# The last tile's pair sums in float32 over two PSUM banks, in a CIN kernel on one core

### What does this kernel compute?

```python
B, F0, D, H = 1024, 39, 16, 128          # batch, fields, embedding, channels of each layer
def _cin_layer(X0, Xi, W, b):
    Wr = W.reshape(H, F0_, Fi)
    return jnp.einsum('hjk,bjd,bkd->bhd', Wr, X0, Xi) + b[None, :, None]
Xi = X0
for W, b in Ws:                          # three layers, float32
    Xi = _cin_layer(X0, Xi, W, b)
    res.append(Xi.sum(axis=2))
return jnp.concatenate(res, axis=1)
```

### Which lines change?

For tile 127 alone, `x2` is no longer split. `pair_sums_end` multiplies the float32 `x2` with a float32 block-diagonal copy of the fields, in two parts: fields 0 to 19 into the bank of `z`, the remaining 20 columns into the bank of `x1_ps`. ScalarE copies the first part and VectorE the second; `layer2` begins after the first and waits for the second at field 20. The block-diagonal copy `diag_end` lies in a free part of `xa[0]`: GpSimd clears it at the start of tile 124, and eight small DMAs fill it. GpSimd's subtraction `low_x2(126)` moves from the middle of tile 127 to behind its last additions. The six unread matmuls stay between the two pair sums.

```diff
--- before.py
+++ after.py
@@ -79,6 +79,9 @@
 LAST_STEP = NTILES - TILES
 
 
+HALF_J = 20
+
+
 PAIR_AT, SAVE_AT, SPLIT_AT, XN_AT = 4, 6, 6, 4
 R_FROM, R_CHUNKS = CHUNKS + 8, 6
 
@@ -176,6 +179,13 @@
         w0_b = out2[:, 0:ZT * HID].rearrange("p (g m) -> p g m", m=HID)
 
 
+        diag_end = xa[NSTEPS % 2][:, 0, 0:TILE_B * JX].rearrange("p (b j) -> p b j", j=JX)
+
+
+        end_a = z[:, 0:TILE_B * HALF_J].rearrange("p (b j) -> p b j", j=HALF_J)
+        end_b = x1_ps[:, 0:TILE_B * (JX - HALF_J)].rearrange("p (b j) -> p b j", j=JX - HALF_J)
+
+
         s_w0_in = sem("s_w0_in")
         s_consts = sem("s_consts")
         s_w1 = [sem(f"s_w1_{q}") for q in range(CHUNKS)]
@@ -223,6 +233,9 @@
         s_out1 = sem("s_out1")
         s_out2 = sem("s_out2")
         s_last = sem("s_last")
+        s_end_clear = sem("s_end_clear")
+        s_end = sem("s_end")
+        s_end_half = sem("s_end_half")
 
         block = ctx.enter_context(nc.Block())
 
@@ -293,6 +306,14 @@
                         sp.wait_ge(s_pair, TILES * g)
                     place_diag(g + 1)
 
+
+            last = NSTEPS - 1
+            sp.wait_ge(s_end_clear, 1)
+            sp.wait_ge(s_xn[last % 2], 16 * (last // 2 + 1))
+            for b in range(TILE_B):
+                rows = slice(b * EMB, (b + 1) * EMB)
+                sp.dma_start(diag_end[rows, b, :], xn[last % 2][rows, TILES - 1, :]).then_inc(s_end, 16)
+
             done = BATCH - GROUP_B
             sp.wait_ge(s_out2, NGROUPS - 1)
             sp.dma_start(out[2][:, 0:done], out2[:, 0:done]).then_inc(s_store, 16)
@@ -349,6 +370,14 @@
                     pe.wait_ge(s_out2, tile // GROUP_TILES)
                 split_matmul(pair_ps[:, :, :], x2_h[tile % 2][:, :], x2_l[tile % 2][:, :],
                              diag_h[par][:, t, :, :], diag_l[par][:, t, :, :], True, True).then_inc(s_pair, 1)
+
+            def pair_sums_end():
+                pe.wait_ge(s_end, 16 * TILE_B)
+                pe.wait_ge(s_x2, NTILES)
+                pe.wait_ge(s_out0, NSTEPS)
+                for part, js in ((end_a, slice(0, HALF_J)), (end_b, slice(HALF_J, JX))):
+                    pe.matmul(part[:, :, :], x2[(NTILES - 1) % 2][:, :], diag_end[:, :, js],
+                              start=True, stop=True).then_inc(s_pair, 1)
 
             def layer2(i, js):
                 if js.start == 0:
@@ -402,8 +431,10 @@
 
             for _ in range(WARM_TAIL):
                 pe.matmul(z[:, :], x1_h[0][:, 0:P], w1_h[:, 0:CJ, :], start=True, stop=True)
-            pair_sums(NTILES - 1)
-            layer2(NGROUPS - 1, slice(0, FIELDS))
+            pair_sums_end()
+            layer2(NGROUPS - 1, slice(0, HALF_J))
+            pe.wait_ge(s_end_half, 1)
+            layer2(NGROUPS - 1, slice(HALF_J, FIELDS))
 
         @block.scalar
         def _(act):
@@ -528,8 +559,9 @@
                         round_x2(tile - 1)
                     weigh(tile, c)
             save_pair(NTILES - 2)
-            round_x2(NTILES - 1)
-            save_pair(NTILES - 1)
+            act.wait_ge(s_pair, NTILES)
+            act.activation(pair[:, 0:HALF_J, GROUP_B - TILE_B:GROUP_B],
+                           end_a[:, :, :].rearrange("k b j -> k j b"), ACT.Copy).then_inc(s_pair_sb, 1)
 
         @block.vector
         def _(dve):
@@ -680,11 +712,13 @@
 
             dve.wait_ge(s_x2l, last - 1)
             dve.tensor_tensor(x2[par][:, :], acc_d[par][:, 0, :], acc_a[par][:, 0, :], ALU.add).then_inc(s_x2, 1)
-            dve.wait_ge(s_x2h, NTILES)
-            dve.tensor_tensor(x2_l[par][:, :], x2[par][:, :], x2_h[par][:, :].bitcast(F32),
-                              ALU.subtract).then_inc(s_x2l, 1)
+            dve.wait_ge(s_pair, NTILES + 1)
+            dve.tensor_scalar(pair[:, HALF_J:JX, GROUP_B - TILE_B:GROUP_B],
+                              end_b[:, :, :].rearrange("k b j -> k j b"), 1.0, None,
+                              ALU.mult).then_inc(s_end_half, 1)
             dve.wait_ge(s_out0, NSTEPS)
             dve.tensor_scalar(out0[:, :], out0[:, :], b0_16[:, 0:1], None, ALU.add).then_inc(s_last, 1)
+            dve.wait_ge(s_end_half, 1)
             save_out1(NGROUPS - 1)
             save_out2(NGROUPS - 1)
 
@@ -721,6 +755,10 @@
                 pool.tensor_tensor(w1_l[:, fields_of(q), :], w1_f[:, fields_of(q), :],
                                    w1_h[:, fields_of(q), :].bitcast(F32), ALU.subtract).then_inc(s_w1l, 1)
             for tile in range(NTILES):
+                if tile == LAST_STEP:
+
+                    pool.wait_ge(s_out0, NSTEPS)
+                    pool.memset(diag_end[:, :, :], 0.0).then_inc(s_end_clear, 1)
                 par = tile % 2
                 whole, half = acc_a[par][:, :, :], acc_a[par][:, 0:2, :]
                 chained = CHAIN * tile - max(0, tile - LAST_STEP)
@@ -728,7 +766,7 @@
                 for k in range(adds):
                     pool.wait_ge(s_act, act_through(tile, ACT_CHUNKS[k + 1]))
                     add(whole, whole, prod[k][:, :, :], chained + k).then_inc(s_chain, 1)
-                    if k == 2 and tile >= 1:
+                    if k == 2 and 1 <= tile < NTILES - 1:
                         low_x2(tile - 1)
                     if k == 2 and tile == 0:
                         low_xn(0)
@@ -738,6 +776,7 @@
                 if tile == NTILES - 1:
                     add(acc_a[par][:, 0, :], acc_a[par][:, 0, :], acc_a[par][:, 1, :],
                         chained + adds + 1).then_inc(s_chain, 1)
+                    low_x2(tile - 1)
                     continue
                 pool.wait_ge(s_dve, dve_through(tile, DVE_CHUNKS[-1]))
                 add(half, half, acc_d[par][:, :, :], chained + adds + 1).then_inc(s_chain, 1)
```

### What did one profiled run look like?

One profiled execution on the slowest core, in us unless ns is written; L12 is line 12 of the kernel. 1 busy time (PEld: TensorE's weight loads), 2 busy tenths in 40 slices (PEclk: granted clock), 3 DMA queues, 4 the chain that ended last, 5 costly groups with the idle time before them and its releaser, 6 DMA issues.

```text
span 1165.6 us, 21579 instructions
## 1 busy us (share of the span) xinstructions
PE 1152.4 (99%) x5478; PEld 960.2 (82%) x5478; DVE 998.9 (86%) x2987; ACT 942.5 (81%) x3135; POOL 992.7 (85%) x1067
## 2 busy tenths in 40 slices
PE   7999999999999999999999999999999999999998
PEld 4788888888888888888888888888888888888887
DVE  6899996999879897899978999799997999969985
ACT  6888886888778887788868888588985888958873
POOL 6899996999969998799978999689996999969994
DMA  9322220222211222112222212222112222112000
GB/s 338 131 88 90 91 90 5 89 88 90 91 27 70 88 89 91 65 42 79 89 88 91 65 32 88 87 91 91 55 43 85 90 91 91 26 66 90 10 22 39
DMA packets 53756, 92.44 MB, mean 79 GB/s; under 512 B 42624, under 2 KB 47104, under 8 KB 49408
## 3 DMA queue, kind: packets, MB, share of 16 engines
q1 hardware_dynamic: 53056, 90.54, 22.3%
q10 hardware_dynamic: 576, 0.53, 0.1%
HBM read 84.21 MB, written 1.57 MB: 74 GB/s over the span
## 4 chain that ended last, share of the span: by engine, by line
PE 94%; POOL 2%; SPq 1%; DMA 1%; DVE 1%; ACT 1%; issue 0%; POOLq 0%; DVEq 0%; ACTq 0%
PE y L312 24%; PE y L310 24%; PE y L311 24%; PE third L361 6%; PE x_ps L310 4%; PE x_ps L312 4%; PE x_ps L311 4%; PE third L310 2%; PE third L311 2%; PE third L312 2%; POOL acc_a L696 1%; SPq L260 1%; DMA xa<-x_all 1%; POOL w_l L721 1%; PE x_ps L323 1%
## 5 line engine op out<-in xcount | busy, mean ns | idle before, releaser
L696 POOL TENSOR_TENSOR acc_a<-acc_a,prod 128x512 f32<-128x512 f32 x508 | 665.4, 1310 | 101.9 <-ACT prod L449 67.3
L449 ACT ACTIVATE prod<-y,xn 128x128 f32<-128x128 f32 x2032 | 584.5, 379 | 155.2 <-PE y L312 143.7
L584 DVE SCALAR_TENSOR_TENSOR acc_d<-y,xn,acc_d 128x128 f32<-128x128 f32 x2192 | 621.4, 342 | 71.2 <-PE y L312 66.2
L310 PE MATMUL y<-w_h,x_h 128*128 128x512 f32 (+1 forms) x1280 | 501.2, 392 | 2.1 <-DVE x_l L558 1.8
L312 PE MATMUL y<-w_h,x_l 128*128 128x512 f32 (+1 forms) x1280 | 497.7, 389 | 0.0
L311 PE MATMUL y<-w_l,x_h 128*128 128x512 f32 (+1 forms) x1280 | 496.5, 388 | 0.0
L312 PEld LDWEIGHTS y<-w_h,x_l 128*128 128x128 f32 x1280 | 240.5, 188 | 50.4
L310 PEld LDWEIGHTS y<-w_h,x_h 128*128 128x128 f32 x1280 | 241.1, 188 | 47.7 <-DVE x_l L558 2.1
L311 PEld LDWEIGHTS y<-w_l,x_h 128*128 128x128 f32 x1280 | 241.4, 189 | 46.1
L449 ACT ACTIVATE acc_a<-y,xn 128x128 f32<-128x128 f32 x512 | 146.9, 375 | 37.9 <-PE y L312 33.2
L419 ACT ACTIVATE z_h<-z 128x512 fp32r<-128x512 f32 (+1 forms) x220 | 135.1, 614 | 3.7 <-DVE z L539 2.4
(11 more groups left out here) (56 smaller groups left out, 754.3 us busy)
## 6 DMA issues: line engine op xcount, KB each, us to landing
xa<-x_all SPq DMA_DIRECT2D x30, 2304.0 KB, 8.7
diag_h<-xn_h SPq DMA_DIRECT2D x256, 10.0 KB, 1.8
diag_l<-xn_l SPq DMA_DIRECT2D x256, 10.0 KB, 1.8
xn<-x_row SPq DMA_DIRECT2D x32, 80.0 KB, 8.3
w_s<-w SPq DMA_DIRECT2D x1, 2496.0 KB, 15.1
pair<-w SPq DMA_DIRECT2D x9, 256.0 KB, 10.2
xa<-x_all SPq DMA_DIRECT2D x2, 1024.0 KB, 11.7
xa<-x_all SPq DMA_DIRECT2D x2, 768.0 KB, 9.7
```

Of the source, the lines that this page charges most:

```text
L310: pe.matmul(out_, w_h, m_h, start=start, stop=False)
L449: last = act.activation(dst[:, s, :], y[bank][:, s, :], ACT.Copy, scale=xn[g % 2][:, t, CJ * c + s:CJ * c + s + 1])
L584: step = dve.scalar_tensor_tensor(out=acc, in0=y[bank][:, s, :], scalar=x, in1=acc if f else b1_row[:, :], op0=ALU.mult, op1=ALU.add)
L696: return pool.tensor_tensor(out_, in0, in1, ALU.add)
```

### How fast was the old version?

| quantity | value |
|---|---|
| median of three runs | 1166.64 us (1166.33 to 1166.85) |
| profiled execution, its own time | 1167.39 us |
| span of its trace | 1165.6 us |
| mean granted TensorE clock | 1.000 |
| busy PE / POOL / DVE / ACT | 1152.4 / 992.7 / 998.9 / 942.5 us |
| share of PE in the chain that ended last | 94% |

### What happened to the run time?

New time over old: 1.002, so close to no change.

The changed kernel takes 1169.09 us (median of 17 executions, 1167.76 to 1170.65) against 1166.64 us before (median of 17, 1166.05 to 1167.99): +2.45 us, ratio 1.002 with a 95% interval of 1.0013 to 1.0028. The profiled execution took 1169.29 us, its span is 1167.5 us, and its mean granted TensorE clock is 0.997 instead of 1.000. Half of that difference has nothing to do with the tail: the clock was also at 0.50 between 22 and 25.4 us, near the start, which the profiled execution of the kernel before did not show.

What follows compares the result with a forecast made beforehand. The end was taken as set by a chain: GpSimd's last sums, x2, last pair sums, their copy, then 8.97 us of last layer on TensorE. A later start (+0.53) and memset (+0.29) gave +0.8, 1167.5 us, range 1166.7 to 1168.3.

Steps and rivals of the forecast that it cites:

- The memset: Clearing 320 columns on GpSimd, where TensorE already waits 0.54 us, costs 0.29 us and delays all behind it by that.
- The step that failed: Tail on TensorE: pair sums of tile 126 take 0.56 us, then six unread matmuls about 1.38 us, ending at 1153.88.
- The rival: In the last layer, a lower clock doubles 8.97 us, to about 1176.5 us; all times slower by over 0.2%: 0.07.
- The order of the waits: Tail: pair sums of 126 start after GpSimd's last sums, at 1151.94 instead of 1150.70; last layer 0.53 us later.
- The float32 pair sums: Last tile: first 160-column part 0.45 us to its result, copy of half 0.36 instead of 0.44, signals 0.06.

### Why was the prediction wrong?

It said +0.8 us, 1167.5 us in a range of 1166.7 to 1168.3, and gave 0.90 to a change within 0.2%. Measured were 1169.09 us, +2.45, outside the range.

**The main cause** of the measured outcome is the move of GpSimd's subtraction for tile 126 behind its last additions. The kernel before with that one move alone took 1169.52 us, +2.63 against its 1166.89 in those runs; the changed kernel with the subtraction put back took 1166.56 us, -0.33, which is within the noise. The move does two things. It delays the pair sums of tile 126 and the six matmuls whose result nobody reads, which stand in TensorE's program ahead of the last tile's pair sums. And it lengthens TensorE's rest from 1.29 to 2.68 us, after which the granted clock fell to 0.50 for about 3.4 us. With six more unread matmuls in that rest and everything else as changed, the clock stayed at 1.00 in the profiled execution, the last layer started 5.80 instead of 7.34 us behind the last `y` matmul (the last one of the second layer; 5.14 before), and the kernel took 1168.11 us. So of the 2.20 us by which the last layer starts later, the clock makes 1.54, and the later order, less what the float32 pair sums gain, 0.66; the memset adds 0.28.

**The step that failed** is the term for the stretch between the pair sums of tile 126 and the last layer. It was priced with durations from the kernel before: 0.56 us for the pair sums and 1.38 us for the six matmuls. Measured were 0.96 and 2.53 us, 1.55 us more, since nearly all of it ran at 1.2 GHz. With the six more matmuls in the rest the same two took 0.55 and 1.39 us. The prediction's own sum contained the rest that did it (the start of the pair sums of 126 moved from 1150.70 to 1151.94), but it carried durations read at the full clock across it.

**The rival was named at the wrong place.** A fall of the clock was the strongest way to a slower time, but its price was put on the 8.97 us of the last layer, 1176.5 us, and every time slower by over 0.2% together was given a chance of 0.07. In the trace the clock is back at 1.00 from 1155.2 us, before the last layer starts at 1156.08, and that again took 8.97 us. The fall costs what ran right behind the rest, some 1.5 us. The Trainium skill, in "TensorE: Matmul & The Clock Gate", section "What's actually happening", says that the rate follows how busy the array has been lately and has two states, idle at 1.2 and busy at 2.4 GHz; by that rule, the trace agrees, with 0.50 and 1.00 in whole stretches. The same section calls the number of slow matmuls at a kernel's start "run-variable", which was not looked at here. What varied here is whether the clock fell: 16 of the 17 executions of the changed kernel have a mean clock of 0.997, one has 0.999, and that one took 1167.76 us.

**What held.** The order of the waits: the pair sums of 126 started 1.40 us later relative to the last `y` matmul (1.24 forecast, with the subtraction taken at 0.41 us, the distance to the next start; it took 0.46 before and 0.50 with the change), and the six behind them, not `x2`, held up the last tile. At full clock, the eight executions with the filled rest in which the clock kept up took 1167.98 us (median, by their mean clock) against 1166.87 of the kernel before where it kept it, +1.1 (forecast +0.8). Moving the six matmuls ahead of the pair sums of 126 instead brought the time to 1166.99 us. The memset: 0.28 us between two subtractions on either side of it, forecast 0.29. One reading behind that term was wrong: 0.54 us was taken as TensorE's wait at that place, but it is the idle time between two weight loads, and the matmuls stood still there for 0.11 us before and 0.40 with the change. TensorE did wait for GpSimd, so the conclusion held. The float32 pair sums: 0.83 us from their start to the last layer, forecast 0.87; with the subtraction put back the last layer started 0.76 us sooner behind the last `y` matmul than before. In these traces the two-bank float32 part was a small gain, of which 0.28 us went to the memset, and the moved subtraction turned the whole into a loss.

**What stays open.** By the mean clock of the executions, a rest of 1.3 us was sometimes followed by a fall as well (3 of 33 executions of the kernel before, 4 of 11 with the six ahead); why in these and not in the others was not looked into. Only the profiled executions show where the clock fell, so for the others that it was the tail is not shown.

### What carries over to other kernels?

Before an operation is moved off one engine's last stretch, look who waits for it on another engine and what stands behind that in program order: here 0.41 us saved on GpSimd pushed TensorE's leftover work and six filler matmuls, which stand ahead of the last result, back by 1.4 us. Where a change lengthens a rest of TensorE, price the matmuls behind it at both clock levels, for as long as the trace shows a fall to last, and not only the longest stage that follows. Fillers that are to keep TensorE's clock up belong into the rest, ahead of the wait: put there, they left 3 of 11 executions at the lower mean clock instead of 16 of 17. Behind the wait they queued, which cost 1.33 us at full clock.

### What did the runs show of the hardware that was not expected?

After a rest of TensorE's matmuls of 2.7 us the granted clock went to 0.50 and stayed there for about 3.4 us, though matmuls ran back to back. It fell not in the rest but behind it, 0.04 us after the matmuls had begun again with the change and 0.5 us after with the subtraction moved alone. After 1.3 us it stayed at 1.00 in all four profiled tails (the kernel before, the subtraction put back, the two with fillers ahead). The length of the rest does not settle it: near 20 us, behind several shorter rests, a rest of 1.78 us of the changed kernel was followed by a fall, and one of 1.77 us at the same place in the kernel before was not.

VectorE's sum of the last tile's two partial sums took 0.53 us where the subtraction stood behind the additions on GpSimd (0.53 with the change, 0.52 to 0.56 in three of the experiments) and 0.29 to 0.30 us where it stood ahead of them. It ended before TensorE was free, so it cost nothing; its cause was not tested.
